# First attention's softmax weights divided before their transposes, its values as the stationary operand, and the order of work remade

**Profile.** How to read it: one execution, slowest core, us unless ns; L and a number is a source line. 1 busy time by engine, 2 the same in 40 slices (tenths; PEclk the granted TensorE clock), 3 DMA queues, 4 the chain that set the end, 5 groups by cost and what they waited for, 6 DMA issues and landing times.

```text
span 842.0 us, 16684 instructions
## 1 busy us (share of the span) xinstructions
PE 710.8 (84%) x5500; PEld 608.5 (72%) x5500; DVE 606.0 (72%) x1454; ACT 410.9 (49%) x971; POOL 477.0 (57%) x652
## 2 busy tenths in 40 slices
PE   2768999999998998999899899989987779998500
PEld 2546788888886887888798788878865458888500
DVE  1425688888896887889798788969879744544754
ACT  0413347566563655556465555636457435665200
POOL 0014557667566666657666665757568544424684
PEclk9959999999998999999999999989998759999855
DMA  8420000000000100101000010000000023431243
GB/s 311 178 113 7 21 2 20 8 21 27 2 28 0 27 13 15 28 1 28 1 28 21 8 27 2 28 1 21 10 13 20 11 80 116 123 108 51 87 149 97
DMA packets 34708, 38.97 MB, mean 46 GB/s; under 512 B 7777, under 2 KB 31713, under 8 KB 33985
## 3 DMA queue, kind: packets, MB, share of 16 engines
q1 hardware_dynamic: 30704, 29.63, 10.7%
q0 software_dynamic: 3920, 8.28, 3.7%
HBM read 29.03 MB, written 8.86 MB: 45 GB/s over the span
## 4 chain that ended last, share of the span: by engine, by line
PE 57%; DVE 14%; POOL 10%; issue 10%; ACT 4%; DMA 3%; another core or an unknown queue 0%; SPq 0%; POOLq 0%; DVEq 0%; ACTq 0%
PE qb L668 6%; PE ob L668 6%; PE sa L708 5%; PE sa L668 5%; PE ob L729 5%; PE sx L798 5%; PE mb L668 3%; PE xo L808 3%; PE qb L697 3%; PE sa L715 3%; PE sx L788 3%; POOL Px L2535 3%; POOL ids_hbm L2476 2%; PE mb L776 2%; PE ob L736 2%
## 5 line engine op out<-in xcount | busy, mean ns | idle before, releaser
L2419 POOL TENSOR_TENSOR Px<-Px,mxx 128x512 f32<-128x512 f32 x128 | 133.4, 1044 | 58.0 <-DVE mxx L1868 57.2
L2413 POOL TENSOR_TENSOR Pa<-Pa,mxa 128x512 f32<-128x512 f32 x64 | 66.6, 1041 | 87.2 <-DVE mxa L1802 87.2
L1340 ACT ACTIVATE PTx<-sx 128x512 f32<-128x512 f32 x128 | 76.1, 594 | 62.1 <-PE sx L798 61.5
L1868 DVE TENSOR_REDUCE mxx<-Px 128x4 f32<-128x512 f32 x128 | 87.8, 686 | 4.4
L1865 DVE TENSOR_TENSOR Px<-sx,comb 128x512 f32<-128x512 f32 x128 | 87.6, 684 | 3.1 <-PE sx L788 2.2
L1332 ACT ACTIVATE Px<-Px 128x512 f32<-128x512 f32 x128 | 80.4, 628 | 9.7 <-POOL Px L2419 9.4
L798 PE MATMUL sx<-ident,Px 128*128 128x128 f32 x512 | 80.6, 281 | 3.1 <-ACT Px L1332 1.6
L1294 ACT ACTIVATE Pa<-Pa 128x512 f32<-128x512 f32 x64 | 40.4, 632 | 71.8 <-POOL Pa L2413 71.8
L708 PE MATMUL sa<-KT,QT 128*128 128x128 f32 x512 | 74.1, 291 | 0.8 <-DVE QT L1790 0.8
L708 PEld LDWEIGHTS sa<-KT,QT 128*128 128x128 f32 x512 | 69.0, 204 | 5.4 <-issue 3.1
L1790 DVE COPY QT<-qb 128x512 f32<-128x512 f32 x64 | 44.0, 687 | 36.0 <-PE qb L697 28.6
(11 more groups left out here) (270 smaller groups left out, 1940.0 us busy)
## 6 DMA issues: line engine op xcount, KB each, us to landing
stage<-in_wqnT SPq DMA_DIRECT2D x1, 2048.0 KB, 11.2
stage<-in_wo SPq DMA_DIRECT2D x1, 2048.0 KB, 13.2
xT<-in_xT SPq DMA_DIRECT2D x16, 128.0 KB, 3.1
stage<-in_wfc SPq DMA_DIRECT2D x1, 2048.0 KB, 7.4
stage<-in_wpj SPq DMA_DIRECT2D x1, 2048.0 KB, 12.0
ctxT<-in_ctxT SPq DMA_DIRECT2D x16, 128.0 KB, 2.5
x_res<-in_x SPq DMA_DIRECT2D x16, 128.0 KB, 3.1
x_hbm<-x SPq DMA_DIRECT2D x16, 128.0 KB, 2.9
```

Of the source, the lines that this page charges most:

```text
L1340: act.activation(PTx[:, n % 2, :], sx[1][:], ACT.Copy).then_inc(b_pT, 1)
L1868: dve.tensor_reduce(mxx[:, n, :], masked, AX.X, ALU.max).then_inc(w_mx, 1)
L2413: gp.tensor_tensor(scores, scores, mxa[:].unsqueeze(2).to_broadcast([128, HC, 128]), ALU.subtract)\
L2419: gp.tensor_tensor(scores, scores, mxx[:, n, :].unsqueeze(2).to_broadcast([128, HC, 128]), ALU.subtract)\
```

**Old kernel.**

| what | value |
| --- | --- |
| median of 3 runs | 842.03 us |
| profiled execution | 843.87 us, its span 842.0 us |
| TensorE (PE) busy | 710.8 us, 84% |
| VectorE (DVE) busy | 606.0 us, 72% |
| GpSimd (POOL) busy | 477.0 us, 57% |
| ScalarE (ACT) busy | 410.9 us, 49% |
| mean granted TensorE clock | 0.925 of full speed |
| `Pa` exponential on ScalarE, L1294 | 64 times, 632 ns each |
| subtraction of the maximum on GpSimd, L2413 | 64 times, 1041 ns each |
| reciprocal of the sums, L1811 | 64 times, 172 ns each |
| division on VectorE, L1813 | 64 times, 425 ns each |
| table scatter on GpSimd, L2476 | 28 times, 992 ns each |

**Reference program.**

```python
# 1: latent attention (16 heads, values are a shared 64-wide latent times wkv_b)
q = (rmsnorm(x @ wq_a) @ wq_b).reshape(b, s, 16, 192)     # last 64 rotated (rope)
ckv = x @ wkv_a                                           # 64 latents, 64 rope keys
kv = (rmsnorm(ckv[..., :64]) @ wkv_b).reshape(b, s, 16, 256)
scores = einsum('bqhd,bkhd->bhqk', qf, kf) * 192 ** -0.5  # causal
out = einsum('bhqk,bkhd->bqhd', softmax(scores), v)
x = layernorm(x + out.reshape(b, s, 2048) @ wo)
# 2: cross attention, 32 heads of 8, causal and padding mask
x = layernorm(x + xattn(x, ctx))
# 3: experts, top 2 of 8
h = square(relu(einsum('nc,ecd->ned', x, w_fc)))
x = layernorm(x + einsum('nec,ne->nc', h @ w_proj, w_tok))
```

**Patch.**

- `mla_exp`: one activation per head instead of one per group of four. It takes the masked scores, adds the negated maximum as its bias, and sums each row (`accum_out`). The scale is multiplied into a weight once, at the start.
- `mla_less_max` (GpSimd, 128x512) goes; `mla_weigh` (GpSimd, 128x512) comes: it multiplies the weights by the reciprocals of the sums, before the transposes.
- `mla_values`: the 128x64 latents are the stationary operand, and the transposed weights the moving one, in two matmuls of 256 columns that write partitions 0 to 63 and 64 to 127. The result is already transposed.
- `mla_out_norm` (VectorE) and `mla_out_T` (TensorE) go; a reciprocal of a 128x4 tile remains.
- `route_scatter`: one indirect DMA a call, the calls spread over the list, two to a sequence instead of four after each second one.
- The lists of all engines are reordered: transposes, values and projection of a sequence's later groups now stand one step later, among the next sequence's first groups, and the routing is one step later too. The order in the expert stage differs in a few neighbouring places.

```diff
             def mla_probs_T(i, n):
-                have(pe, a_ex, i, NCA, n + 1)
+                have(pe, g_w, i, NCA, n + 1)
...
-                for j in range(HC):
-                    last = pe.matmul(ob[:, j * 65:(j + 1) * 65], PTa[:, n % 2, j * 128:(j + 1) * 128], kv[:],
+                for a in range(2):
+                    last = pe.matmul(ob[64 * a:64 * a + 64, 0:256], kv[:],
+                                     PTa[:, n % 2, :].rearrange("p (k a t) -> p a k t", k=2, a=2)[:, a],
                                      start=True, stop=True)
                 last.then_inc(p_pv, 1)
-
-            def mla_out_T(i, n):
-                have(pe, v_o, i, NCA, n + 1)
-                for k in range(2):
-                    last = pe.transpose(ob[:, k * 128:(k + 1) * 128],
-                                        Oa[:, 2 * k:2 * k + 2, :].rearrange("p h c -> p (h c)"), ident[:])
-                last.then_inc(p_oT, 1)
...
             def mla_exp(i, n):
-                have(act, g_sub, i, NCA, n + 1)
-                act.activation(Pa[:, n % 2, :], Pa[:, n % 2, :], ACT.Exp, scale=MLA_SCALE).then_inc(a_ex, 1)
+                have(act, v_mx, i, NCA, n + 1)
+                for j in range(HC):
+                    head = Pa[:, n % 2, j * 128:(j + 1) * 128]
+                    act.activation(head, head, ACT.Exp, bias=nmx[:, n % 2, j:j + 1],
+                                   accum_out=sums[:, n % 2, j:j + 1]).then_inc(a_ex, 1)
...
-                dve.tensor_reduce(mxa[:], masked, AX.X, ALU.max).then_inc(v_mx, 1)
-
-            def mla_out_norm(i, n):
...
-                dve.reciprocal(rec[:].unsqueeze(2), o[:, :, KL:KL + 1]).then_inc(v_rc, 1)
-                have(dve, v_rc, i, NCA, n + 1)
-                dve.tensor_tensor(Oa[:], o[:, :, 0:KL], rec[:].unsqueeze(2).to_broadcast([128, HC, KL]), ALU.mult)\
-                   .then_inc(v_o, 1)
+                dve.tensor_reduce(nmx[:, n % 2, :], masked, AX.X, ALU.max, negate=True).then_inc(v_mx, 1)
+
+            def mla_sums_reciprocal(i, n):
+                have(dve, a_ex, i, NCA * HC, (n + 1) * HC)
+                dve.reciprocal(rec[:, n % 2, :], sums[:, n % 2, :]).then_inc(v_rc, 1)
...
-            def mla_less_max(i, n):
-                have(gp, v_mx, i, NCA, n + 1)
-                scores = Pa[:, n % 2, :].rearrange("p (h s) -> p h s", h=HC)
-                gp.tensor_tensor(scores, scores, mxa[:].unsqueeze(2).to_broadcast([128, HC, 128]), ALU.subtract)\
-                  .then_inc(g_sub, 1)
+            def mla_weigh(i, n):
+                have(gp, v_rc, i, NCA, n + 1)
+                probs = Pa[:, n % 2, :].rearrange("p (h s) -> p h s", h=HC)
+                gp.tensor_tensor(probs, probs, rec[:, n % 2, :].unsqueeze(2).to_broadcast([128, HC, 128]), ALU.mult)\
+                  .then_inc(g_w, 1)
...
-            def route_scatter(i):
-                n = sparse_batch(i)
-                if n:
+            def route_scatter(i, a):
+                if sparse(i):
...
-                    for s in range(i + 1 - n, i + 1):
-                        for a in range(TOPK):
-                            gp.indirect_dma_start(ids_hbm, bass.IndirectOffsetOnAxis(slotu[:, s, a:a + 1], 0),
-                                                  tok[:, s:s + 1], None).then_inc(d_id, 16)
+                    gp.indirect_dma_start(ids_hbm, bass.IndirectOffsetOnAxis(slotu[:, i, a:a + 1], 0),
+                                          tok[:, i:i + 1], None).then_inc(d_id, 16)
```

More of the change, by code:

```diff
@@ L155, in decoder_layer @@
         QT = sb("QT", [128, HC * 128])
-        mxa = sb("mxa", [128, HC])
+        nmx = sb("nmx", [128, 2, HC])
+        sums = sb("sums", [128, 2, HC])
         Pa = sb("Pa", [128, 2, 512])
         PTa = sb("PTa", [128, 2, 512])
-        rec = sb("rec", [128, HC])
+        rec = sb("rec", [128, 2, HC])
         Oa = sb("Oa", [128, HC, KL])
@@ L556, in _ @@
             pipeline(sp, step)
+            load_pad(14)
+            load_ctx(15)
+            store_x2(12)
             load_pad(15)
             store_x2(13)
+            load_row(0)
             load_row(1)
-            load_row(0)
             load_table()
@@ L870, in step @@
             def step(j):
[L872 to L875, removed]
+                if there(j - 1): mla_probs_T(j - 1, 2)
+                if there(j - 3): xat_probs_T(j - 3, 4)
+                if there(j - 4): route_T(j - 4)
+                if there(j - 3): xat_values(j - 3, 2)
+                if there(j - 3): xat_values(j - 3, 3)
@@ new lines, in step @@
+                if there(j - 1): mla_values(j - 1, 1)
+                if there(j - 1): mla_probs_T(j - 1, 3)
+                if there(j): mla_query_T(j, 0)
+                if there(j - 3): xat_scores(j - 3, 7)
+                if there(j - 4): route_logits(j - 4)
+                if there(j - 3): xat_probs_T(j - 3, 5)
+                if there(j): mla_query(j, 1)
+                if there(j): mla_scores(j, 0)
+                if there(j - 2): xat_keys_T(j - 2)
+                if there(j - 1): mla_values(j - 1, 2)
@@ new lines, in step @@
+                if there(j - 3): xat_values(j - 3, 4)
+                if there(j - 3): xat_values(j - 3, 5)
+                if there(j - 1): mla_values(j - 1, 3)
+                if there(j - 2): xat_queries_T(j - 2, 0)
+                if there(j): mla_query_T(j, 1)
+                if there(j - 3): xat_probs_T(j - 3, 6)
+                if there(j - 2): xat_scores(j - 2, 0)
+                if there(j - 2): xat_queries_T(j - 2, 1)
+                if there(j): mla_scores(j, 1)
+                if there(j): mla_query(j, 2)
@@ new lines, in step @@
+                if there(j - 2): xat_scores(j - 2, 1)
+                if there(j - 1): mla_project(j - 1)
+                if there(j - 3): xat_probs_T(j - 3, 7)
+                if there(j - 4): route_count(j - 4)
+                if there(j - 2): xat_scores(j - 2, 2)
+                if there(j): mla_query_T(j, 2)
+                if there(j): mla_probs_T(j, 0)
+                if there(j - 2): xat_probs_T(j - 2, 0)
+                if there(j - 3): xat_values(j - 3, 6)
+                if there(j - 3): xat_values(j - 3, 7)
@@ L876, in step @@
+                if there(j): mla_values(j, 0)
+                if there(j - 2): xat_scores(j - 2, 3)
+                if there(j - 3): xat_unfold(j - 3)
+                if there(j): mla_query(j, 3)
+                if there(j - 2): xat_probs_T(j - 2, 1)
+                if there(j - 2): xat_scores(j - 2, 4)
+                if there(j): mla_scores(j, 2)
+                if there(j - 3): xat_out_T(j - 3)
+                if there(j + 1): mla_latents(j + 1)
                 if there(j): mla_probs_T(j, 1)
@@ L886, in step @@
+                if there(j - 3): xat_project(j - 3)
+                if there(j): mla_scores(j, 3)
+                if there(j - 1): xat_x_T(j - 1)
+                if there(j + 1): mla_latents_T(j + 1)
+                if there(j - 2): xat_scores(j - 2, 5)
+                if there(j - 2): xat_probs_T(j - 2, 3)
+                if there(j - 1): xat_qkv(j - 1)
                 if there(j + 1): mla_query(j + 1, 0)
-                if there(j - 2): xat_values(j - 2, 2)
-                if there(j - 2): xat_values(j - 2, 3)
@@ L1031, in _ @@
             pipeline(pe, step)
+            mla_probs_T(15, 2)
+            xat_probs_T(13, 4)
+            xat_values(13, 2)
+            route_T(12)
+            xat_values(13, 3)
+            xat_scores(13, 7)
+            mla_values(15, 1)
+            route_logits(12)
+            mla_probs_T(15, 3)
+            xat_probs_T(13, 5)
+            xat_keys_T(14)
+            mla_values(15, 2)
+            xat_values(13, 4)
+            xat_values(13, 5)
+            xat_queries_T(14, 0)
+            xat_probs_T(13, 6)
+            mla_values(15, 3)
+            xat_scores(14, 0)
+            xat_values(13, 6)
+            xat_queries_T(14, 1)
+            xat_probs_T(13, 7)
+            xat_scores(14, 1)
+            mla_project(15)
+            xat_values(13, 7)
+            xat_scores(14, 2)
+            xat_probs_T(14, 0)
+            xat_unfold(13)
+            xat_probs_T(14, 1)
+            xat_scores(14, 3)
             xat_values(14, 0)
             xat_values(14, 1)
+            xat_scores(14, 4)
+            xat_out_T(13)
+            xat_probs_T(14, 2)
+            xat_project(13)
             xat_scores(14, 5)
+            xat_values(14, 2)
             xat_x_T(15)
-            xat_probs_T(14, 2)
+            xat_probs_T(14, 3)
+            xat_qkv(15)
+            xat_probs_T(14, 4)
+            xat_values(14, 3)
+            route_T(13)
             xat_scores(14, 6)
-            xat_qkv(15)
-            xat_values(14, 2)
+            xat_values(14, 4)
+            route_logits(13)
+            xat_probs_T(14, 5)
             xat_scores(14, 7)
[L1041 to L1044, removed]
             xat_keys_T(15)
-            xat_values(14, 3)
-            xat_values(14, 4)
```

(206 more changed lines are left out.)

293 lines of the change are left out of this document (70 added, 223 removed).

**After the run.** Run time went down by 3.3%.

The kernel after took 815.18 us (median of 4 runs, 813.59 to 816.9) against 842.1 us for the kernel before: a ratio of 0.9669, 95% interval 0.9632 to 0.9705, or 26.9 us less. The profiled execution has a span of 813.1 us against 842.0 us.

A forecast was written before the change was run, and what follows sets the result against it. The prediction took TensorE to bound the kernel. From 842 us it subtracted 36 us for TensorE's work and 10 us for spread scatters, and added 5 us for VectorE: 801 us, range 783 to 821 us.

The forecast's parts named there:

- TensorE bounds the steady state: Where the change acts, TensorE is the limit: busy 461 of 480 us, VectorE 405, with room on GpSimd and ScalarE.
- TensorE's work falls by 36 us: First attention: transposes go and values take about 0.5 us, saving 0.56 us a group, 36 us for 16 sequences.
- Spread scatters give back 10 us of TensorE's idle time: Steady stretch: scatters issued spread may return part of TensorE's 19 us of idling, counted as 10 us.
- The exponential with sums costs ScalarE 80 us, off the path: Four activations with sums cost ScalarE about 1.3 us more a group, some 80 us, on an engine with 207 us idle.
- A longer path from scores to weights could make TensorE wait: With only two `Pa` buffers, TensorE waits 0.8 us in each group instead of saving; time about 855 us.
- VectorE holds back 5 us: VectorE loses the division but stands nearly nine tenths busy, so not all the saving arrives: 5 us taken off it.

**Why the kernel became 3.3% faster, and what the prediction missed.**

The main cause is that TensorE, the limit of the steady state, has less work, with fewer stalls beside it. With TensorE's former work put back into the new kernel (two transposes and four matmuls a group instead of two matmuls), the profiled span was 838.6 us instead of 813.1: 25.5 us. With nothing but the table scatters changed, issued singly, the old kernel's span went from 842.0 to 830.1 us: 11.9 us. Against this stands a loss at the start: with the first sequence's x loaded ahead of the expert weights again, the new kernel's span was 801.0 us: 12.1 us.

These kernels make a chain from the one before to the one after. `x1` is the first attention's normalised result, transposed for each of the 16 sequences. "Start" is the time to the first of these transposes, "middle" from there to the last of them, and "rest" from there to the end, all in us of the profiled execution. The last column is the ratio to the kernel before, times 842.1 us.

| kernel | start | middle | rest | span | by ratio |
| --- | --- | --- | --- | --- | --- |
| before | 97.1 | 536.9 | 208.0 | 842.0 | 842.1 |
| before, scatters single | 97.6 | 520.9 | 211.6 | 830.1 | 827.5 |
| after, with TensorE's former work | 115.6 | 511.5 | 211.5 | 838.6 | 837.3 |
| after | 114.1 | 490.0 | 209.0 | 813.1 | 814.2 |
| after, first x loaded early | 100.8 | 490.1 | 210.1 | 801.0 | 799.4 |

The 46.9 us gained in the middle are thus 16.0 us for the scatters, 21.5 us for TensorE's work, and 9.4 us between these two for what was not parted there: the new order, VectorE's lighter load and the softmax on ScalarE. An addition of 508 ns a group on VectorE, in the place of the former division of 425 ns, lengthened the middle of the new kernel by 11.0 us (501.0 instead of 490.0) and its span by 11.7. So VectorE's lighter load can be the whole of the 9.4 us, and the order need not have a part in it; that it has none is not shown.

The parts are not independent: scatters four in a row cost the new kernel 24.0 us of its span, twice the 11.9 us that they cost the old one (by the ratios, 22.7 and 14.6). The stalls themselves did not grow. From 110 to 590 us TensorE waited 14.4 us in five places behind the scatters of the old kernel, and 13.4 us in five places in the new one with the scatters in a row. The difference is in what takes their place. In the old kernel with single scatters TensorE waited 11.1 us in 13 places for VectorE's normalisation of `x1` (1.8 us before), a wait that the new kernel does not have at all there. The old order with the old load on VectorE could not use all that the scatters gave back.

A stall also had a price behind it, more than half of what it cost in waiting. After TensorE had worked for 1.97 of 5 us, it ran the next 5 us at half of the full clock. Summed over the middle, the clock not granted was worth 10.2 us before and 1.7 us with single scatters. In the new kernel it was 5.1 us, and 14.6 us with the scatters in a row. These sums are estimates from slices of 5 us.

Point by point, the prediction was 801 us with a range of 783 to 821 us, and the time was 815.2 us, in the range but 14 us above the likeliest case.

- **TensorE bounds the steady state.** Right. It was busy 461 of 480 us before and 468 after, and in the new kernel the chain of waits between 380 and 425 us holds TensorE alone.
- **TensorE's work falls by 36 us.** The mechanism was right, the size too large. The price of the new values was taken from the fold at the start (16 records in 1.97 us) as 0.5 us a group. They took 0.58 us, which makes 0.84 + 0.22 - 0.58 = 0.48 us a group, 31 us in 64 groups, and 25.5 us by the run that put the work back. That the opposite halves overlap was borne out: with both matmuls on one half a group took 1.01 us, and the span was 22.6 us longer.
- **Spread scatters give back 10 us of TensorE's idle time.** Right in kind, and a little low: 11.9 us of span in the old order, 24.0 us in the new. That more than half of it would come from the granted clock was not in the prediction.
- **The exponential with sums costs ScalarE 80 us, off the path.** It cost 59 us (410.9 to 469.6 us busy), 0.92 us a group and not 1.3. The row that the prediction had for an accumulator's read gives four times 0.19 us; the rest of its 1.3 us had no row. The chain of waits between 380 and 425 us has no ScalarE in it.
- **A longer path from scores to weights could make TensorE wait.** It did not: from 110 to 590 us TensorE waited for the multiplied weights once, for 0.4 us. The price of this case does not add up either: 0.8 us in each of 64 groups is 51 us, and "instead of saving" would make it 842 + 51 = 893 us. The 855 us that were named come out nearly if the saving is kept, 801 + 51 = 852.
- **VectorE holds back 5 us.** VectorE is near the limit as was said, and 32.5 us of extra work in it cost 11.7 us. But the term stands in the sum as a loss alone, and the removed division can be a gain of its own: it is the nearest cause for the 9.4 us that scatters and TensorE's work leave in the middle.
- **The step that failed** is that the sum held no term for the start. The reordered list of loads puts the first x behind 4 MB of expert weights, and TensorE began its first latents at 49.07 us instead of 36.02. The load put back ahead of them was worth 12.1 us, nearly the whole distance from 801 to 815 us. It could be read from the change to the list of loads: `load_xT(j + 2)` at the end of a step became `load_xT(j + 1)`, so the first x moved from the pass with j = -2 to the one with j = -1, behind that pass's wait for the folds and its loads of the expert weights.

With this load put right the span was 801.0 us, the figure of the prediction. That is luck in part: TensorE's work gave less than the 36 us counted, and the scatters, VectorE's lighter load and the order together gave more than the 10 - 5 us counted for them.

What stays open: the 3.7 us that the first sequence still loses with the load put right, and how the 9.4 us divide between VectorE's lighter load and the order. The order was not run by itself, since the two versions' stages differ.

**What to carry to other kernels.**

When a pipeline is deepened or its lists are remade, read the first pass of the list of loads as well as the steady state: a load moved one step later can be free in the middle and cost its whole wait at the start. Where TensorE is the limit, a product that is to be transposed afterwards can be had already transposed by making the small operand the stationary one, and two such products on opposite halves of the array's columns overlapped here. Short instructions that stand in a row on an engine which looks idle on average can stall the limiting engine, and here a stall of up to 3 us cost its length and more than half as much again, since the clock fell behind it. What spreading them gives depends on which engine comes next: here it was VectorE, whose load had to fall too.

**What the runs showed of the hardware.**

Four float32 records of 256 moving columns with a 128x64 stationary operand took 0.58 us on alternating halves of the columns, and 1.01 us on one half where both matmuls wrote the same place. Sixteen records of 256 moving columns with a 128x128 stationary operand took 3.45 us, 0.86 us for four: one half alone was slower than the full width.

The granted clock fell to half behind a stall of TensorE. In the old kernel it was 0.50 from 260 to 265 us, with TensorE busy throughout, after an idle time of 3.0 us in the 5 us ahead. With the scatters single there was no such stall there, and it was 1.00.

A small load can be slow in the middle of the kernel. One step of the kernel after took 36.9 us (275.9 to 312.8, by the transposes of `x1`), where the next took 32.2 (to 345.0), and the chain of waits has this piece in it:

```profile
280.35 7.91 DMA pad<-in_padmask
288.25 0.02 issue
288.28 0.29 DVE comb L1883
```

It is the broadcast load of a sequence's padding mask, 16 KB. In the new list of loads it stands right behind the store of a sequence's result, which waits for VectorE, so its 7.91 us stood on the path. It was no single case: VectorE waited for this load in four of the 16 sequences of the new kernel and in none of the old. The view of this tile, for the new kernel and then the last line for the old:

```profile
DMA pad<-in_padmask: 4.6, 4
DMA to landing us min/median/max: 2.8/4.8/7.9
```

```profile
DMA to landing us min/median/max: 3.0/3.4/3.8
```

These waits of VectorE stand ahead of TensorE's longest ones in the new kernel, 4.7 us in four places from 110 to 590 us. So the new list of loads has a second weak place besides the first x. From one sequence's transposes of `x1` to the next's, the four steps took 36.9, 33.4, 33.1 and 33.4 us, where the shortest took 32.2, which makes at most some 8 us: an estimate, for no run moved this load. Nor did one tell why it became slower.
